# Graph attention in a four-layer GNN: scores spread over the lanes by one matmul a tile, and a step between TensorE and its readers

## The chip, the cores and the metric

One core of a Trainium2 chip. The metric is the time of one execution in device microseconds; each time shown is one run, and the median of three is the kernel's time.

## The reference

Four graph layers follow each other over 6250 nodes, each with a residual. The change lies in the first one, an attention over 200,000 edges in four heads of 32 (sorted by `dst`):

```python
a = einsum('ehd,ehd->eh', q[src], k[dst]) / sqrt(D)      # a score per edge and head
m = segment_max(a, dst)                                  # per node and head
ex = exp(a - m[dst])
agg = segment_sum(v[src] * (ex / segment_sum(ex, dst)[dst])[:, :, None], dst)
```

The layers behind it (relations, sums over neighbours) are not touched.

## The kernel before

`attention_pass` holds five hand-written programs, one per engine (`sync`, `gpsimd`, `scalar`, `tensor`, `vector`), that run side by side and meet only at semaphores. The edges are cut into tiles of 128, one edge per lane; four tiles (`GT`) are a group, and there are 416 groups. Edges are sorted by their node, so a tile falls into one window of 128 nodes, and a 0/1 matrix `hot` (edge by node) moves values between edges and nodes as a matmul. The softmax is a running one: each window keeps its maximum so far (`top`) and its sums (`acc`), and a new maximum fades the sums first.

One group passes through these stations:

- POOL (GpSimd) issues four indirect DMAs that fetch the query and value rows of the group's edges into a ring of 8 (`st.gather`, L816), then three that scatter records for a later layer (L911; not related to attention). It may start on the next ring place when the semaphore `s_mix` says that a group's values have been used.
- ACT (ScalarE) builds `hot` from the edge's place (`away` L924, L935) and its complement `cold` (L930). PE (TensorE) turns `hot` (L1002) and ACT copies it to `hot_t` (L950).
- PE fetches the keys of the edges (L980), DVE (VectorE) multiplies them by the queries and adds up 32 columns each (`score`: 128 edges x 4 tiles x 4 heads).
- The scores are spread: PE writes, per tile and head, a 128x128 square in which row = node, column = edge, with the score where the edge belongs to the node and a very negative number elsewhere. `cold` times `none4` gives those (L964); the score is cut into two bf16 parts `s_hi` and `s_lo`, and each is added by a 128x128 matmul of its own (L969), 32 a group. DVE takes the maximum over the columns (`tile_tops`, L1051).
- DVE carries the running maximum on (`running_top`, `new_top` L1074) and how far it rose (`drop`). PE sends the new maximum back to the edges (L991, `top_rows`, signal `s_top_row`). DVE subtracts it from the score (`over_top`, L1092, signal `s_below`), ACT takes the exponential (L942, `s_weight`), DVE multiplies the values by it (`mix`, L1104, `s_mix`), PE adds the values up per node (L1010, `s_product`), and DVE fades the old sums (`fade_sum`, L1039) and adds the new ones (`gather_up`, L1046).

Every program walks over steps; in one step it works on several groups at different stations, as `steps((5, 4, 2, 1))` on PE says: group +5 is turned, +4 gets its keys, +2 is spread, +1 is topped and summed. The order in a step is the order of the code. PE's is keys, first half of the spread, L991, second half, turning, sums. On DVE, `over_top` of a group stands behind `new_top` of the same group with a few accumulations between, so that PE's L991 lies between two neighbouring pieces of DVE's step. All 16 `over_top` columns go through one PSUM strip, `top_rows`.

Of the kernel before, what the change touches and what calls it, by code (L numbers as in the profile page):

```python
# [842 lines left out]
def attention_pass(k):  # L843
# [3 lines left out]
    with ExitStack() as ctx:  # L847
        sb = scratch(k, ctx, "att")
        top = sb("top", [P, W + 1, H])
# [8 lines left out]
        s_hi = sb("s_hi", [P, 2, GT * H], BF16)  # L858
        s_lo = sb("s_lo", [P, 2, GT * H], BF16)
# [12 lines left out]
        top_rows = k.psum[3][:, 256:256 + GT * H]  # L872
        spread = k.banks[:, 4:4 + GT, :]
        flat_src = k.rec["src"].rearrange("p t c -> (p t) c")

        names = ("hot", "chill", "widen", "weight", "fade", "turned", "key", "spread", "top_row", "turn", "mixed_sum", "tops", "acc",
                 "score", "below", "reduce", "mix", "away", "clear", "keys")
        s_hot, s_chill, s_widen, s_weight, s_fade, s_flat, s_key, s_spread, s_top_row, s_turn, s_product, s_top, s_sum, \
            s_score, s_below, s_reduce, s_mix, s_away, s_clear, s_keys = (k.sem(f"s_a_{n}") for n in names)
# [5 lines left out]
        def sync(e):  # L885
            for c in range(BLOCKS):
                if c >= NREC:
                    e.wait_ge(s_sum, 2 * GT * (c - NREC + 1) * RG)
# [27 lines left out]
        def scalar(e):  # L916
            for g5, g3, g1 in steps((5, 3, 1)):
                if g5 is not None:

                    e.wait_ge(*st.loaded(g5))  # L920
                    if g5 >= 1:
                        e.wait_ge(s_hot, g5)
                    for t in range(GT):
                        i = e.activation(away[:, t, :], col[:, :], ACT.Abs, bias=st.rows(g5, LOC, LOC + 1)[:, t, :], scale=-1.0)  # L924
                    i.then_inc(s_away, 1)
                if g3 is not None:
                    e.wait_ge(s_hot, g3 + 1)
                    if g3 >= 2:
                        e.wait_ge(s_spread, 2 * (g3 - 1))
                    e.activation(cold[:, g3 % 2, :, :], hot[:, g3 % 8, :, :], ACT.Copy, bias=1.0, scale=-1.0).then_inc(s_chill, 1)  # L930
                if g5 is not None:
                    e.wait_ge(s_away, g5 + 1)
                    if g5 >= 8:
                        e.wait_ge(s_product, g5 - 7)
                    e.activation(hot[:, g5 % 8, :, :], away[:, :, :], ACT.Relu, bias=k.ones[:, 0:1], scale=-1.0).then_inc(s_hot, 1)  # L935
                if g1 is not None:
                    e.wait_ge(s_hot, g1 + 1)
                    if g1 >= 2:
                        e.wait_ge(s_product, g1 - 1)
                    e.copy(hot_f[:, g1 % 2, :, :], hot[:, g1 % 8, :, :]).then_inc(s_widen, 1)  # L940
                    e.wait_ge(s_below, g1 + 1)
                    e.activation(mixed[g1 % 2][:, :, :, D], over_top[:, g1 % 2, :].rearrange("p (t h) -> p t h", t=GT),  # L942
                                 ACT.Exp).then_inc(s_weight, 1)
                    e.wait_ge(s_top, (GT + 2) * (g1 + 1))
                    e.activation(drop[:, g1 % 4, :, :], drop[:, g1 % 4, :, :], ACT.Exp).then_inc(s_fade, 1)
                if g5 is not None:
                    e.wait_ge(s_turn, g5 + 1)
                    if g5 >= 4:
                        e.wait_ge(s_top_row, g5 - 3)
                    e.copy(hot_t[:, g5 % 4, :, :], turned).then_inc(s_flat, 1)  # L950

        def tensor(e):
            e.wait_ge(s_keys, 16)
            e.wait_ge(s_clear, 1)

            def spreads(g, half):
                b = g % 2
                if half == 0:
                    e.wait_ge(s_score, 4 * (g + 1))
# [12 lines left out]

            for g5, g4, g2, g1 in steps((5, 4, 2, 1)):
                if g4 is not None:
                    at = windows_of(e, win, g4 * GT, GT)
                    e.wait_ge(s_flat, g4 + 1)
                    if g4 >= 1:
                        e.wait_ge(s_score, 4 * (g4 - 1) + 1)
                    for t in range(GT):
                        i = e.matmul(key_rows[:, t, :], hot_t[:, g4 % 4, t, :], keys[:, bass.ds(at[t], 1), :].rearrange("p a f -> p (a f)"),  # L980
                                     start=True, stop=True)
                    i.then_inc(s_key, 1)
                if g2 is not None:
                    spreads(g2, 0)
                if g1 is not None:
                    e.wait_ge(s_top, (GT + 2) * g1 + GT + 1)
                    e.wait_ge(s_flat, min(g1 + 4, GROUPS))
                    if g1 >= 1:
                        e.wait_ge(s_below, g1)
                    for t in range(GT):  # L990
                        i = e.matmul(top_rows[:, t * H:(t + 1) * H], hot_t[:, g1 % 4, t, :], new_top[:, g1 % 2, t, :], start=True, stop=True)  # L991
                    i.then_inc(s_top_row, 1)
                if g2 is not None:
                    spreads(g2, 1)
                if g5 is not None:
                    e.wait_ge(s_hot, g5 + 1)
                    if g5 >= 4:
                        e.wait_ge(s_below, g5 - 3)
                    if g5 >= 1:
                        e.wait_ge(s_flat, g5)  # L1000
                    for t in range(GT):
                        i = e.transpose(turned[:, t, :], hot[:, g5 % 8, t, :], k.ident_b[:, :])  # L1002
                    i.then_inc(s_turn, 1)
# [9 lines left out]
        def vector(e):  # L1013
# [4 lines left out]
            e.wait_ge(s_clear, 3)  # L1018

            def running_top(g, t):  # L1020
                if t == 0:
                    at[g] = windows_of(e, win, g * GT, GT)
                    e.wait_ge(s_reduce, 2 * (g + 1))
                    if g >= 2:
                        e.wait_ge(s_fade, g - 1)
# [28 lines left out]
            for g4, g3, g2, g1, g0 in steps((4, 3, 2, 1, 0)):  # L1054
                if g1 is not None:
                    running_top(g1, 0)
                if g0 is not None:
                    fade_sum(g0, 0)
                if g1 is not None:
                    running_top(g1, 1)  # L1060
                if g3 is not None:
                    e.wait_ge(s_score, 4 * g3 + 1)
                    e.tensor_reduce(score[:, g3 % 4, :], qk[:, :, :].rearrange("p t (h d) -> p (t h) d", h=H), AX, ALU.add).then_inc(s_score, 1)
                if g1 is not None:
                    running_top(g1, 2)
                if g0 is not None:
                    gather_up(g0, 0)
                if g1 is not None:
                    running_top(g1, 3)
                if g0 is not None:  # L1070
                    fade_sum(g0, 1)
                if g1 is not None:
                    e.wait_ge(s_top, (GT + 2) * g1 + GT)
                    e.tensor_tensor(new_top[:, g1 % 2, :, :], old_top[:, g1 % 2, :, :], tile_top[:, g1 % 2, :, :], ALU.max).then_inc(s_top, 1)  # L1074
                if g3 is not None:
                    e.wait_ge(s_score, 4 * g3 + 2)
                    if g3 >= 2:
                        e.wait_ge(s_spread, 2 * (g3 - 1))
                    e.tensor_copy(s_hi[:, g3 % 2, :], score[:, g3 % 4, :]).then_inc(s_score, 1)
                if g0 is not None:  # L1080
                    gather_up(g0, 1)
                if g1 is not None:
                    e.wait_ge(s_top, (GT + 2) * g1 + GT + 1)
                    e.tensor_tensor(drop[:, g1 % 4, :, :], old_top[:, g1 % 2, :, :], new_top[:, g1 % 2, :, :], ALU.subtract).then_inc(s_top, 1)
                if g3 is not None:
                    e.wait_ge(s_score, 4 * g3 + 3)
                    e.tensor_tensor(s_lo[:, g3 % 2, :], score[:, g3 % 4, :], s_hi[:, g3 % 2, :], ALU.subtract).then_inc(s_score, 1)
                if g0 is not None:
                    fade_sum(g0, 2)
# [3 lines left out]
                if g0 is not None:  # L1093
# [961 lines left out]
```

## Time and profile before

| what | value |
|---|---|
| runs, us | 19215.93, 19220.76, 19126.16 |
| median, us | 19215.93 |
| profiled execution, its own time, us | 19229.84 |
| its span, us | 19228.1 |
| mean granted clock of TensorE | 0.633 |
| attention pass in the span, us | 3125 to 8548 |
| groups in the pass | 416 |

The span is the time from the first to the last instruction of the profiled execution; 1.7 us of its own time lie around it. A timeline row gives start, duration, engine, line, operation, output and input, and in brackets how long the engine had been idle before it and whose signal ended that.

### The profile page before, as it was taken

The numbers are of one execution on the slowest core, as the hardware profiler recorded it, in microseconds if no ns is written. First come the engines' busy times: TensorE is split into PE (matmuls) and PEld (weight loads), VectorE is DVE, ScalarE is ACT, GpSimd is POOL, SyncE is SP. The second block draws the span as 40 slices with busy tenths as digits, with TensorE's granted clock in tenths as the row PEclk, the third lists the DMA queues.
The fourth block names the chain that finished last, engine by engine and source line by source line (L and its number), as shares of the span: only waits on it lengthen the run. The fifth ranks groups of instructions, "written<-read, shape, count | busy, mean of one in ns | idle before, by whom it ended". The sixth has DMA issues, their size and how long they took to land. (4 is left out here: it accounts for less than half of the span.)

```text
span 19228.1 us, 209784 instructions
## 1 busy us (share of the span) xinstructions
PE 9643.6 (50%) x56575; PEld 7368.7 (38%) x56575; DVE 9689.9 (50%) x34050; ACT 2766.5 (14%) x7303; POOL 11174.6 (58%) x11501
## 2 busy tenths in 40 slices
PE   4165444666666666653555555555533333433333
PEld 1011112555555555541344444444432333322223
DVE  4177665555555555553555555666653333422233
ACT  0000111222222222222211111111110000200000
POOL 4714665555555555554466666666656666466666
PEclk6576666777777777776655555555555555655555
DMA  2001112111111111122211111222222222311212
GB/s 67 10 1 33 46 44 60 48 49 49 48 49 49 48 49 49 48 64 72 82 49 49 50 49 50 53 53 53 53 58 54 54 54 54 102 50 50 51 50 58
DMA packets 677229, 988.29 MB, mean 51 GB/s; under 512 B 232313, under 2 KB 475762, under 8 KB 675954
## 3 DMA queue, kind: packets, MB, share of 16 engines
q0 software_dynamic: 392896, 680.65, 13.8%
q1 hardware_dynamic: 283186, 294.20, 5.0%
q8 instruction: 493, 8.08, 0.2%
q14 instruction: 654, 5.36, 0.1%
HBM read 795.17 MB, written 178.86 MB: 51 GB/s over the span
## 5 line engine op out<-in xcount | busy, mean ns | idle before, releaser
L816 POOL DMA_INDIRECT far_att<-table_qv,recs_att x1664 | 1598.3, 961 | 2161.3 <-DVE mix_att L1104 1748.2
L1750 DVE TENSOR_TENSOR acc<-banks,acc 128x128 f32 x3328 | 965.2, 290 | 3280.2 <-remote 2411.4
L695 POOL DMA_INDIRECT rec_dst<-stage_dst_sort,row_dst_sort x1563 | 1564.1, 1001 | 1525.1 <-ACT stage_dst_sort L630 835.2
L816 POOL DMA_INDIRECT far_rel_dst<-table_xw,recs_rel_dst x1664 | 1586.1, 953 | 1148.2 <-issue 447.4
L816 POOL DMA_INDIRECT far_sum_dst<-table_h,recs_dst x1664 | 1636.3, 983 | 819.6 <-issue 487.2
L816 POOL DMA_INDIRECT far_sum_src<-table_h,recs_src x1664 | 1628.8, 979 | 825.9 <-issue 481.0
L816 POOL DMA_INDIRECT far_rel_src<-table_xw,recs_rel_src x1664 | 1599.1, 961 | 872.6 <-issue 449.7
L1573 DVE TENSOR_TENSOR acc<-banks,acc 128x128 f32 x3328 | 965.2, 290 | 1699.3 <-remote 1175.8
L1708 PE MATMUL banks<-far_sum_src,hot_sum_src 128*128 128x128 f32 x3328 | 794.8, 399 | 1506.7 <-DVE hot_sum_src L1741 678.1
L1708 PE MATMUL banks<-far_sum_dst,hot_sum_dst 128*128 128x128 f32 x3328 | 774.9, 386 | 1482.8 <-DVE hot_sum_dst L1741 686.0
L911 POOL DMA_INDIRECT rec_src<-moved_att,row_src x1248 | 1219.5, 977 | 397.0 <-issue 380.1
L1010 PE MATMUL banks<-mix_att,hot_f_att 128*128 128x140 f32 x3328 | 908.2, 454 | 854.8 <-DVE acc L1046 854.2
L1708 PEld LDWEIGHTS banks<-far_sum_src,hot_sum_src 128*128 128x128 f32 x3328 | 670.5, 291 | 1632.4 <-issue 862.0
L1708 PEld LDWEIGHTS banks<-far_sum_dst,hot_sum_dst 128*128 128x128 f32 x3328 | 647.4, 280 | 1614.0 <-issue 812.1
L969 PE MATMUL banks<-ident_b,s_lo_att 128*128 128x128 bf16 x6656 | 1094.7, 232 | 301.8 <-issue 298.4
L1092 DVE TENSOR_TENSOR over_top_att<-score_att,banks 128x16 f32<-128x16 f32 x416 | 71.1, 171 | 2323.2 <-remote 2309.0
L969 PE MATMUL banks<-ident_b,s_hi_att 128*128 128x128 bf16 x6656 | 1084.7, 234 | 150.1 <-issue 147.0
L1010 PEld LDWEIGHTS banks<-mix_att,hot_f_att 128*128 128x128 f32 x3328 | 782.1, 327 | 925.4 <-DVE mix_att L1104 925.4
L1051 DVE TENSOR_REDUCE tile_top_att<-banks 128x8 f32<-128x1024 f32 x832 | 1011.4, 1216 | 59.3 <-remote 31.7
L1499 PE MATMUL banks<-far_rel_dst,hot_s_rel_dst 128*128 128x128 f32 x3328 | 838.5, 432 | 116.7 <-issue 97.7
L969 PEld LDWEIGHTS banks<-ident_b,s_lo_att 128*128 128x128 bf16 x6656 | 704.5, 106 | 498.3 <-issue 348.0
L1499 PE MATMUL banks<-far_rel_src,hot_s_rel_src 128*128 128x128 f32 x3328 | 828.4, 428 | 121.5 <-issue 100.3
(338 smaller groups left out, 22947.2 us busy)
## 6 DMA issues: line engine op xcount, KB each, us to landing
table_xw<-xw_rel_tables SPq DMA_DIRECT2D x98, 512.0 KB
far_att<-table_qv,recs_att POOLq DMA_INDIRECT x1664
far_rel_dst<-table_xw,recs_rel_dst POOLq DMA_INDIRECT x1664
far_rel_src<-table_xw,recs_rel_src POOLq DMA_INDIRECT x1664
far_sum_src<-table_h,recs_src POOLq DMA_INDIRECT x1664
far_sum_dst<-table_h,recs_dst POOLq DMA_INDIRECT x1664
rec_dst<-stage_dst_sort,row_dst_sort POOLq DMA_INDIRECT x1563
rec_src<-moved_att,row_src POOLq DMA_INDIRECT x1248
```

Source lines behind the costliest of these rows:

```text
L695: e.indirect_dma_start(out=flat_dst, out_offset=bass.IndirectOffsetOnAxis(ap=row["dst"][:, c + i:c + i + 1], axis=0), in_=stage["dst"][:, ...
L816: e.indirect_dma_start(out=self.far[:, g % RING, t, :], out_offset=None, in_=table, in_offset=bass.IndirectOffsetOnAxis(ap=index, axis=0)) ...
L911: e.indirect_dma_start(out=flat_src, out_offset=bass.IndirectOffsetOnAxis(ap=k.row_src[:, t:t + 1], axis=0), in_=moved[:, b, i, :], in_off ...
L969: i = e.matmul(spread[:, t, h * P:(h + 1) * P], s[:, b, c:c + 1].to_broadcast([P, P]), k.ident_b[:, :], start=False, stop=(h == H - 1 and ...
L1010: i = e.matmul(sums[t], hot_f[:, g1 % 2, t, :], mix[:, g1 % 2, t, :], start=True, stop=True)
L1051: e.tensor_reduce(tile_top[:, g % 2, t:t + 2, :].rearrange("p t h -> p (t h)"), spread[:, t:t + 2, :].rearrange("p t (h n) -> p (t h) n", ...
L1092: e.tensor_tensor(over_top[:, g1 % 2, :], score[:, g1 % 4, :], top_rows, ALU.subtract).then_inc(s_below, 1)
L1499: i = e.matmul(sums[g0 % 3][:, t, :], hot_s[:, g0 % 4, t, :], st.far[:, g0 % RING, t, :], start=True, stop=True)
L1573: e.tensor_tensor(acc[:, bass.ds(at[t], 1), :], sums[g0 % 3][:, t:t + 1, :], acc[:, bass.ds(at[t], 1), :], ALU.add).then_inc(k.s_sum, 1)
L1708: i = e.matmul(sums[g % 4][:, t, :], hot[:, g % HOT, t, :], st.far[:, g % RING, t, :], start=True, stop=True)
L1750: e.tensor_tensor(acc[:, bass.ds(at[t], 1), :], sums[g0 % 4][:, t:t + 1, :], acc[:, bass.ds(at[t], 1), :], ALU.add).then_inc(k.s_sum, 1)
```

## The change

The scores take another way into the spread. DVE writes both bf16 parts side by side into one block `split` (128 edges x 32: tile, part, head). One PE matmul against the identity transposes the block into 32 rows of 128 (`flipped`, L993). ACT copies these rows four times, once per head, each time scaled by `head_of`, which is 1 on the rows of that head and 0 elsewhere (`rows`, L939, 32 x 512). For each tile one matmul of `chosen` (1 on the eight rows of the tile) with `rows` adds all four heads and both parts at once (L973, 512 columns). So 32 matmuls of 128 columns become one transposition and four of 512, and ACT has four more copies. `chosen`, `head_of` and `tile_of` are made once, before the first group.

The order of the steps is new on all engines: a result of PE is read by ACT or DVE in the step behind, not in the one that made it. PE's step waits at its head for DVE's `over_top` and ACT's `rows` and `hot_t`, then turns (L986), spreads both halves, transposes the scores, fetches keys (L997), sends the tops (L1003) and sums (L1011). The pipeline is two steps longer. POOL's permission to fetch comes from `s_below` (`over_top`) instead of `s_mix`, and the place in the ring stays safe because the credit is counted one group later; SyncE's permission to load records comes from `s_mix` instead of the accumulated sums.

```diff
 def gpsimd(e):
                 if g >= RING:
-                    e.wait_ge(s_mix, g - RING + 1)
+                    e.wait_ge(s_below, g - RING + 2)
                 st.gather(e, g, k.table_qv, IDX)
...
 def scalar(e):
+            for g7, g5, g4, g3, g1 in steps((7, 5, 4, 3, 1)):
...
+                if g3 is not None:
+                    for h in range(H):
+                        i = e.activation(rows[:, g3 % 2, h * P:(h + 1) * P], flipped, ACT.Copy, scale=head_of[:, h:h + 1])
+                    i.then_inc(s_rows, 1)
...
 def tensor(e):
                 for t in (2 * half, 2 * half + 1):
-                    e.matmul(spread[:, t, :], cold[:, b, t, :], k.none4[:, :, :].rearrange("p h n -> p (h n)"),
-                             start=True, stop=False, skip_group_check=True)
-                    for h in range(H):
-                        c = t * H + h
-                        for s in (s_hi, s_lo):
-                            i = e.matmul(spread[:, t, h * P:(h + 1) * P], s[:, b, c:c + 1].to_broadcast([P, P]), k.ident_b[:, :],
-                                         start=False, stop=(h == H - 1 and s is s_lo), skip_group_check=True)
+                    e.matmul(spread[:, t, :], cold[:, b, t, :], k.none4[:, :, :].rearrange("p h n -> p (h n)"), start=True, stop=False)
+                    i = e.matmul(spread[:, t, :], chosen[:, t, :], rows[:, b, :], start=False, stop=True)
                 i.then_inc(s_spread, 1)
 
-            for g5, g4, g2, g1 in steps((5, 4, 2, 1)):
+            for g6, g5, g4, g3, g2, g1 in steps((6, 5, 4, 3, 2, 1)):
+                if g5 is not None:
+                    e.wait_ge(s_flat, g5 + 1)
+                if g3 is not None:
+                    e.wait_ge(s_rows, g3 + 1)
+                if g1 is not None:
+                    e.wait_ge(s_below, g1 + 1)
+                if g6 is not None:
...
+                        i = e.transpose(turned[:, t, :], hot[:, g6 % 8, t, :], k.ident_b[:, :])
...
+                if g3 is not None:
+                    spreads(g3, 0)
+                    spreads(g3, 1)
                 if g4 is not None:
...
+                    e.wait_ge(s_score, 4 * (g4 + 1))
+                    e.transpose(flipped, split[:, g4 % 2, :], k.ident_b[:, :]).then_inc(s_flip, 1)
...
 def vector(e):
+            for g4, g2, g1, g0 in steps((4, 2, 1, 0)):
                 if g1 is not None:
                     e.wait_ge(s_top_row, g1 + 1)
                     e.tensor_tensor(over_top[:, g1 % 2, :], score[:, g1 % 4, :], top_rows, ALU.subtract).then_inc(s_below, 1)
```

DVE where `over_top` stands, before (`s_a_...` are the semaphores; `s_a_tops` is `s_top`, `s_a_acc` is `s_sum`, `s_a_top_row` comes from PE's L991):

```order
L1074 TENSOR_TENSOR new_top_att<-old_top_att,tile_top_att 128x16 [waits s_a_tops]
L1079 CAST s_hi_att<-score_att 128x16 [waits s_a_spread,s_a_score]
L1046 TENSOR_TENSOR acc<-acc,banks 128x140 [waits s_a_acc]
L1084 TENSOR_TENSOR drop_att<-old_top_att,new_top_att 128x16 [waits s_a_tops]
L1087 TENSOR_TENSOR s_lo_att<-score_att,s_hi_att 128x16 [waits s_a_score]
L1039 ISA [waits s_a_acc]
L1039 TENSOR_TENSOR acc<-acc,drop_att 128x132
L1092 TENSOR_TENSOR over_top_att<-score_att,banks 128x16 [waits s_a_top_row]
L1046 TENSOR_TENSOR acc<-acc,banks 128x140 [waits s_a_acc]
L1051 TENSOR_REDUCE tile_top_att<-banks 128x8 [waits s_a_spread]
```

and after:

```order
L1049 TENSOR_TENSOR acc<-acc,banks 128x140 [waits s_a_acc]
L1060 TENSOR_TENSOR over_top_att<-score_att,banks 128x16 [waits s_a_top_row]
L1066 TENSOR_TENSOR qk_att<-far_att,banks 128x512 [waits s_a_score,s_ring7,s_a_key]
L1054 TENSOR_REDUCE tile_top_att<-banks 128x8 [waits s_a_spread]
L1070 TENSOR_TENSOR mix_att<-col,recs_att 128x4x8
L1072 TENSOR_TENSOR mix_att<-far_att,mix_att 128x4x4x32 [waits s_a_weight]
L1076 TENSOR_REDUCE score_att<-qk_att 128x16 [waits s_a_score]
L1054 TENSOR_REDUCE tile_top_att<-banks 128x8 [waits s_a_spread]
```

`over_top` (L1092, now L1060) stood seven rows behind `new_top`; now it opens the step, and the multiplication by the keys, a half of `tile_tops` and `mix` (L1072) follow it.

PE from L991 on, before (of each piece of the spread the first rows):

```order
L991 MATMUL banks<-new_top_att,hot_t_att 128x4 [waits s_a_below,s_a_turned,s_a_tops]
L991 MATMUL banks<-new_top_att,hot_t_att 128x4 x3
L964 MATMUL banks<-none,cold_att 128x512 [waits s_a_reduce]
L969 MATMUL banks<-ident_b,s_hi_att 128x128
L969 MATMUL banks<-ident_b,s_lo_att 128x128
```

and after, the end of one step and the head of the next:

```order
L1003 MATMUL banks<-new_top_att,hot_t_att 128x4 [waits s_a_tops]
L1003 MATMUL banks<-new_top_att,hot_t_att 128x4 x3
L1011 MATMUL banks<-mix_att,hot_f_att 128x140 [waits s_a_acc,s_a_widen,s_a_mix]
L1011 MATMUL banks<-mix_att,hot_f_att 128x140 x3
L986 MATMUL banks<-ident_b,hot_att 128x128 [waits s_a_below,s_a_hot,s_a_rows,s_a_turned]
L986 MATMUL banks<-ident_b,hot_att 128x128 x3
L972 MATMUL banks<-none,cold_att 128x512 [waits s_a_reduce,s_a_chill]
L973 MATMUL banks<-rows_att,chosen_att 128x512
```

L991 had 16 matmuls of L969 ahead and 16 behind it; the tops (now L1003) stand behind the whole spread, ahead of the sums (L1011) alone, and the step's head wait is on L986. Further into the step, at the end of the spread (`TENSOR_LOAD` and `ISA` fetch and set a window's address):

```order
L972 MATMUL banks<-none,cold_att 128x512
L973 MATMUL banks<-rows_att,chosen_att 128x512
L993 MATMUL banks<-ident_b,split_att 32x128 [waits s_a_score]
L97 TENSOR_LOAD win_dst
L997 ISA
L997 MATMUL banks<-x,hot_t_att 128x128
```

The transposition of the scores (L993) stands between the spread of one group and the keys of another, and its semaphore wait is on `score`, the last of the parts that DVE cuts.

## Rows read from the trace of the kernel before

**Rows 1.** The page, busy us and share of the span.

```profile
PE 9643.6 (50%) x56575; PEld 7368.7 (38%) x56575; DVE 9689.9 (50%) x34050; ACT 2766.5 (14%) x7303; POOL 11174.6 (58%) x11501
```

**Rows 2.** By stretch: length, busy us per engine (records), granted clock, DMA share.

```profile
5000.00:6000.00 1000.00, 668.30 (x4956) 567.46 (x4954) 556.75 (x2100) 290.08 (x780) 525.88 (x544) 0.76 0.18 48
```

**Rows 3.** Waits, 3225 to 8500 us: total us, times, longest us.

```profile
ACT mix_att L942 <- DVE over_top_att L1092: 3656.0, 411, 9.6
DVE over_top_att L1092 <- remote: 2309.0, 408, 6.3
POOL far_att L816 <- DVE mix_att L1104: 1748.2, 407, 16.9
```

**Rows 4.** Timeline of DVE over one group: start, duration, idle before, releaser.

```profile
5015.96 0.17 DVE L1092 TENSOR_TENSOR over_top_att<-score_att,banks 128x16 f32<-128x16 f32 x1 [5.42 <-remote]
...
5017.69 0.68 DVE L1104 TENSOR_TENSOR mix_att<-far_att,mix_att 128x512 f32<-128x512 f32 x1
...
5022.23 0.17 DVE L1074 TENSOR_TENSOR new_top_att<-old_top_att,tile_top_att 128x16 f32<-128x16 f32 x1
...
5022.83 0.29 DVE L1039 TENSOR_TENSOR acc<-acc,drop_att 128x132 f32 x1
...
5028.72 0.17 DVE L1092 TENSOR_TENSOR over_top_att<-score_att,banks 128x16 f32<-128x16 f32 x1 [5.59 <-remote]
```

**Rows 5.** Timeline of POOL, first and last of seven issues of that group.

```profile
5018.65 0.97 POOL L816 DMA_INDIRECT far_att<-table_qv,recs_att  x1 [4.18 <-DVE mix_att L1104]
...
5026.28 0.96 POOL L911 DMA_INDIRECT rec_src<-moved_att,row_src  x1 [0.30 <-issue]
```

**Rows 6.** Timeline of PE over the same group.

```profile
5020.73 1.92 PE L980 MATMUL banks<-x,hot_t_att 128*128 x8
5022.44 0.63 PE L964 MATMUL banks<-none,cold_att 128*128 128x512 bf16 x1
5022.86 0.31 PE L969 MATMUL banks<-ident_b,s_hi_att 128*128 128x128 bf16 x1
...
5024.50 1.01 PE L991 MATMUL banks<-new_top_att,hot_t_att 128*128 128x4 f32 x8
5025.37 0.38 PE L964 MATMUL banks<-none,cold_att 128*128 128x512 bf16 x1
...
5027.15 0.22 PE L969 MATMUL banks<-ident_b,s_lo_att 128*128 128x128 bf16 x1 [0.46 <-issue]
...
5028.99 0.38 PE L1002 MATMUL banks<-ident_b,hot_att 128*128 128x128 bf16 x4 [1.51 <-issue]
```

**Rows 7.** Timeline of POOL, PE and DVE where the pass ends.

```profile
8475.12 0.96 POOL L911 DMA_INDIRECT rec_src<-moved_att,row_src  x1 [0.30 <-issue]
...
8477.54 0.17 DVE L1092 TENSOR_TENSOR over_top_att<-score_att,banks 128x16 f32<-128x16 f32 x1 [5.58 <-remote]
...
8485.86 1.01 PE L991 MATMUL banks<-new_top_att,hot_t_att 128*128 128x4 f32 x8
...
8486.91 0.17 DVE L1092 TENSOR_TENSOR over_top_att<-score_att,banks 128x16 f32<-128x16 f32 x1 [2.20 <-PE banks L991]
```

**Rows 8.** Stretches inside rows 6, columns as in rows 2.

```profile
5020.70:5022.60 1.90, 1.90 (x11) 1.83 (x10) 1.90 (x13) 0.00 (x0) 1.29 (x3) 0.50 0.29 93
5024.50:5027.20 2.70, 2.24 (x27) 1.86 (x25) 0.00 (x0) 0.00 (x0) 2.09 (x3) 1.00 0.11 26
```

**Rows 9.** Timeline of ACT at the start of that group.

```profile
5016.16 0.23 ACT L942 ACTIVATE mix_att<-over_top_att 128x16 f32<-128x16 f32 x1 [8.71 <-DVE over_top_att L1092]
...
5016.65 0.59 ACT L950 CAST hot_t_att<-banks 128x512 f32<-128x512 bf16 x1 [0.17 <-PE banks L1002]
5017.13 1.27 ACT L924 ACTIVATE away_att<-col,recs_att 128x128 bf16<-128x128 f32 x4
```

**Rows 10.** Stretch of the relation layer, columns as in rows 2.

```profile
9260.00:11700.00 2440.00, 1270.24 (x8196) 1092.45 (x8196) 1380.58 (x5520) 289.98 (x619) 1583.28 (x1662) 0.52 0.19 49
```

**Rows 11.** Timeline of DVE where the pass starts.

```profile
3220.14 1.23 DVE L1051 TENSOR_REDUCE tile_top_att<-banks 128x8 f32<-128x1024 f32 x1 [31.70 <-remote]
```

More of the change, by code:

```diff
@@ L848, in attention_pass @@
         sb = scratch(k, ctx, "att")
+        PARTS = 2 * GT * H
         top = sb("top", [P, W + 1, H])
@@ L916, in scalar @@
         def scalar(e):
-            for g5, g3, g1 in steps((5, 3, 1)):
-                if g5 is not None:
[L920 to L935, printed above, removed]
+            e.wait_ge(s_clear, 5)
@@ L936, in scalar @@
+            for g7, g5, g4, g3, g1 in steps((7, 5, 4, 3, 1)):
+                if g1 is not None:
+                    e.wait_ge(s_below, g1 + 1)
+                elif g3 is not None:
+                    e.wait_ge(s_flip, g3 + 1)
+                elif g5 is not None:
+                    e.wait_ge(s_turn, g5 + 1)
+                if g5 is not None:
+                    e.copy(hot_t[:, g5 % 4, :, :], turned).then_inc(s_flat, 1)
                 if g1 is not None:
-                    e.wait_ge(s_hot, g1 + 1)
@@ L942, in scalar @@
-                    e.activation(mixed[g1 % 2][:, :, :, D], over_top[:, g1 % 2, :].rearrange("p (t h) -> p t h", t=GT),
-                                 ACT.Exp).then_inc(s_weight, 1)
                     e.wait_ge(s_top, (GT + 2) * (g1 + 1))
                     e.activation(drop[:, g1 % 4, :, :], drop[:, g1 % 4, :, :], ACT.Exp).then_inc(s_fade, 1)
[L946 to L950, printed above, removed]
+                if g7 is not None:
+                    e.wait_ge(*st.loaded(g7))
+                    if g7 >= 1:
+                        e.wait_ge(s_hot, g7)
+                    for t in range(GT):
+                        i = e.activation(away[:, t, :], col[:, :], ACT.Abs, bias=st.rows(g7, LOC, LOC + 1)[:, t, :], scale=-1.0)
+                    i.then_inc(s_away, 1)
@@ new lines, in scalar @@
+                if g4 is not None:
+                    e.wait_ge(s_hot, g4 + 1)
+                    e.activation(cold[:, g4 % 2, :, :], hot[:, g4 % 8, :, :], ACT.Copy, bias=1.0, scale=-1.0).then_inc(s_chill, 1)
+                if g7 is not None:
+                    e.wait_ge(s_away, g7 + 1)
+                    if g7 >= 8:
+                        e.wait_ge(s_widen, g7 - 7)
+                    e.activation(hot[:, g7 % 8, :, :], away[:, :, :], ACT.Relu, bias=k.ones[:, 0:1], scale=-1.0).then_inc(s_hot, 1)
@@ L983, in tensor @@
                 if g2 is not None:
[L984 to L989, printed above, removed]
+                    e.wait_ge(s_top, (GT + 2) * g2 + GT + 1)
                     for t in range(GT):
-                        i = e.matmul(top_rows[:, t * H:(t + 1) * H], hot_t[:, g1 % 4, t, :], new_top[:, g1 % 2, t, :], start=True, stop=True)
+                        i = e.matmul(top_rows[:, t * H:(t + 1) * H], hot_t[:, g2 % 4, t, :], new_top[:, g2 % 2, t, :], start=True, stop=True)
                     i.then_inc(s_top_row, 1)
[L993 to L1003, printed above, removed]
                 if g1 is not None:
@@ L1115, in vector @@
                     e.tensor_tensor(qk[:, :, :], st.far[:, g4 % RING, :, 0:F], key_rows, ALU.mult).then_inc(s_score, 1)
+                if g2 is not None:
+                    tile_tops(g2, 0)
+                if g1 is not None:
+                    e.tensor_tensor(mix[:, g1 % 2, :, HD:], over(col[:, 0:R], GT), st.rows(g1, TYP, TYP + 1).to_broadcast([P, GT, R]), ALU.is_equal)
+                    e.wait_ge(s_weight, g1 + 1)
+                    e.tensor_tensor(mixed[g1 % 2][:, :, :, 0:D], st.far[:, g1 % RING, :, F:2 * F].rearrange("p t (h d) -> p t h d", h=H),
+                                    mixed[g1 % 2][:, :, :, D:D1].to_broadcast([P, GT, H, D]), ALU.mult).then_inc(s_mix, 1)
@@ new lines, in vector @@
+                if g4 is not None:
+                    e.wait_ge(s_score, 4 * g4 + 1)
+                    e.tensor_reduce(score[:, g4 % 4, :], qk[:, :, :].rearrange("p t (h d) -> p (t h) d", h=H), AX, ALU.add).then_inc(s_score, 1)
+                if g2 is not None:
+                    tile_tops(g2, 1)
+                    running_top(g2, 0)
+                if g4 is not None:
+                    e.wait_ge(s_score, 4 * g4 + 2)
+                    if g4 == 2:
+                        e.wait_ge(s_flip, 1)
+                    e.tensor_copy(halves(g4 % 2, 0), by_tile(score[:, g4 % 4, :])).then_inc(s_score, 1)
@@ new lines, in vector @@
+                if g2 is not None:
+                    running_top(g2, 1)
+                if g4 is not None:
+                    e.wait_ge(s_score, 4 * g4 + 3)
+                    e.tensor_tensor(halves(g4 % 2, 1), by_tile(score[:, g4 % 4, :]), halves(g4 % 2, 0), ALU.subtract).then_inc(s_score, 1)
+                if g2 is not None:
+                    running_top(g2, 2)
+                if g0 is not None:
+                    fade_sum(g0, 0)
+                if g2 is not None:
+                    running_top(g2, 3)
@@ new lines, in vector @@
+                if g0 is not None:
+                    gather_up(g0, 0)
+                if g2 is not None:
+                    e.wait_ge(s_top, (GT + 2) * g2 + GT)
+                    e.tensor_tensor(new_top[:, g2 % 2, :, :], old_top[:, g2 % 2, :, :], tile_top[:, g2 % 2, :, :], ALU.max).then_inc(s_top, 1)
+                if g0 is not None:
+                    fade_sum(g0, 1)
+                if g2 is not None:
+                    e.wait_ge(s_top, (GT + 2) * g2 + GT + 1)
+                    e.tensor_tensor(drop[:, g2 % 4, :, :], old_top[:, g2 % 2, :, :], new_top[:, g2 % 2, :, :], ALU.subtract).then_inc(s_top, 1)
@@ L1117, in attention_pass @@
+                if g0 is not None:
+                    gather_up(g0, 1)
+                    for t in (2, 3):
+                        fade_sum(g0, t)
+                        gather_up(g0, t)
         with k.nc.Block() as block:
```

97 lines of the change are left out of this document (27 added, 70 removed).

## The prediction

> **What bounds the kernel now.** The totals come first: no engine is near full; POOL has most, 58% of the span [rows 1]. In a stretch inside the attention pass 78 groups take 1000 us, 12.82 us each, and PE works 8.57, DVE 7.14, ACT 3.72 of them (busy time over 78) [rows 2]. So no engine's work bounds the pass; a round of waits does. The list of waits names its stations: DVE's `over_top` waits 408 times, 2309 us, for a "remote" signal (L1092 waits for PE's tops, L991), ACT's exponential waits for `over_top`, and POOL waits 407 times for `mix` [rows 3].
>
> The timelines put one round together. `over_top` starts at 5015.96; ACT's exponential [rows 9] and DVE's order put `mix` at 5017.69, which ends .68 later, 18.37 [rows 4]. POOL's batch of seven starts .28 behind that, at 18.65, and ends at 26.28 + .96 = 27.24, so it lasts 8.59 [rows 5]. The next `over_top` starts at 28.72, 1.48 behind the batch [rows 4]: one round is 12.76 = 2.69 + 8.59 + 1.48.
>
> Why does `over_top` start 1.48 behind POOL's batch, when it waits for PE alone? By PE's rows L991 began at 5024.50 and ended at 25.51, 3.2 before its reader went; PE itself shows gaps in the same place (matmuls at 27.15, then a gap of 1.51 to 28.99) [rows 6]. Where the pass ends POOL has nothing left after 8476.08, and there L991 ends at 8486.87 and `over_top` starts .04 later; that round takes 9.37 (8486.91 less 8477.54) [rows 7]. So while POOL issues indirect DMAs, PE's answer reaches DVE only after the batch; without them it comes at once. What holds it I can't see in these rows; that the release goes with the end of the batch I take from both.
>
> On this point the Trainium skill (Perfetto Trace Analysis, "Per-instruction lifecycle") says that TensorE's reported end is an estimate, and that its semaphore goes out once PSUM has acknowledged the writes. The trace agrees in that reader and record stand 3.2 us apart here. Going by the record ends, the forecast would be that of the second case below, 17,640; going by the reader's start it is 18,300.
>
> **The change, part by part.** T0 is the start of `over_top`.
>
> *POOL's credit.* POOL waited for `mix`; it now waits for `over_top`. Its first issue comes at T0 + .17 (`over_top` itself) + .28 (as from `mix` to POOL before) = T0 + .45, and was T0 + 2.69. The fetched rows are needed steps later, so they hide in the ring of 8. Gain 2.24 a round, if the release keeps its distance to the batch.
>
> *PE's spread.* 32 matmuls of .22 to .31 a group go; four of 512 columns, a transposition and nothing else come in. A 512-column matmul takes .63 at the lower clock, .42 of it before the next starts, and .38 at the higher [rows 6]; granted clock .50 and 1.00 of full speed, that is 1.2 and 2.4 GHz [rows 8]. The four new ones have 32 rows to contract, which no row shows; by the columns I take them as equal to L964, and half of it (.21) is the other end. This lies off the round as long as the tops are sent before the batch has ended.
>
> *ACT's rows.* Four copies of 32x128 out of PSUM. No row shows them; the nearest are L924, four of 128 columns in 1.27, .32 each (out of SBUF), and the copy of 128x512 out of PSUM, .59 [rows 9]. I take .32, by the 128 columns; ends .23 (the exponential of 16 columns) and .59. ACT rises from 3.72 to about 5.0 a group, 6.1 at the upper end, and stays hidden. It now copies `hot_t` ahead of the exponential (.59 more); between `over_top` and `mix` DVE has a multiplication of .7 and a `tile_tops` of 1.2 to do, which covers that. Uncovered it costs POOL nothing either, as the credit no longer hangs on `mix`.
>
> *The chain inside a step.* PE's head waits for ACT: .17 + .03 + .59 + .23 + 4 x .32 = T0 + 2.3 (3.4 at .59 each). Turning takes .4 to .6, the first half of the spread 4 x .42 at most: T0 + 4.5. The second half waits for DVE's second `tile_tops`, at about T0 + 4.4 (.17, two of 1.23 [rows 11], and three operations taken as .6, a bit under `mix`). It ends at T0 + 6.1, the transposition (.3) and the keys (1.92 at the lower clock [rows 6, 8]) at T0 + 8.3. `new_top` is there earlier: of DVE's 7.14 only `drop` and seven of eight accumulations (.17 to .29 each [rows 4]) stand behind it, so about T0 + 5.8. The tops take 1.01 [rows 6]: T0 + 9.3. With all of it at the higher clock it is T0 + 7.5 (4.4 + .9 + .2 + about 1.0 + 1.0); with the dearer ACT copies the second half ends at T0 + 7.4 (3.4 + .6 + 8 x .42) and the tops at T0 + 10.6. The next `over_top` needs these tops, so on this path "one step between" holds for the spread, the rows and the keys, not for the tops. The batch ends at T0 + .45 + 8.59 = 9.04, and its release comes at T0 + 10.52, behind all of these but the last.
>
> The Trainium skill (TensorE: Matmul & The Clock Gate, "HAM oscillation") warns that idle gaps between bursts bring TensorE back to its lower clock, and the new step has a gap at its head. The trace agrees: .50 after the head gap, 1.00 later in the group [rows 8]. By the rule alone the chain would be the 9.3 instead of 7.5; the sum below is the same by both.
>
> *DVE, SP, setup, depth.* DVE does the same operations in another order (two halves cut into one block instead of two tiles): 0. SP's loads may start earlier by a few us and are wanted many groups later: 0. Four small operations ahead of the loop: under 2 us. Two more steps fill the pipeline, up to 2 x 10.5 = 21; against it the start of the pass has a `tile_tops` that waits 31.70 [rows 11], which the new order may shorten. I take 0 of -32 to +21.
>
> **Sum.** 10.52 in place of 12.76 is 2.24 x 408 rounds = 914. 19,229.8 (the profiled execution's own time) less 914 is 18,316; the median of the runs is 13.9 below that execution, so 18,302, said as 18,300. Its own range: a release .9 earlier or later, 18,000 to 18,650.
>
> **Rivals.**
>
> *The signal is not held any more.* PE has 27 matmuls fewer a group, and most of its readers are a step away; if nothing is held, POOL bounds: a batch and .30 to the next issue [rows 5], 8.89 a round, 3.87 x 408 = 1579 less: 17,640. With PE's chain at 9.3 + .1 it is 3.36 x 408 = 1371, 17,850. POOL need not be so fast: in the relation layer, where it is busiest, 1662 issues take 2440 us, 1.47 each [rows 10], seven 10.28, and that gives 2.48 x 408 = 1012, 18,200. For it speaks the end of the pass [rows 7], against it that all 408 rounds wait [rows 3].
>
> *The sums are held instead (the other side).* PE's last work in a step is L1011, and DVE's `gather_up` waits for it in the middle of its step, ahead of `new_top`. If that signal comes only with the release, T0 + 10.52, then `gather_up` and `new_top` (.4) and the tops (1.0 and .1) follow behind it: T0 + 12.0, 18,920. It turns into a loss when the release comes over .76 later, that is later than T0 + 11.28. The longest wait of `over_top` is 6.3 against 5.59 usual, .7 later, and tops at the lower clock cost about 1.0 more: 13.7 a round, .94 x 408 = 384 more: 19,600. Against it: before, `over_top` is the one large wait of DVE on PE in the list [rows 3].
>
> *It does not do what it says.* `over_top` still needs the tops of the step before; if the round is not POOL's but PE's and the release only keeps company with the batch, moving the credit brings nothing: 12.8 a round, 19,200.
>
> **How the numbers follow.** Held as before, .50; not held, .27; the sums held, .13 (about half of it a loss); nothing changes, .05; anything else, .05. The range runs from POOL's bound, 17,650, to 18,850, a bit under the third case, and leaves out 2 in 10. Faster by over 0.5%: .50 + .27 + .06 + .04 = .87; within 0.5%, .07; slower by over 0.5%, .06. Half a per cent is the distance between the runs shown (19,126 to 19,221), and so about what can be told from no change.
>
> **What would show it.** In the new trace POOL's first issue stands .45 behind `over_top` and its releaser is `over_top`; the period is about 10.5; `over_top` (L1060) still waits for a remote signal some 1.5 behind the batch. If the period is 8.9 to 9.5 and the batches touch, the second case holds. If DVE waits at L1049 for L1011, the third. I am wrong in size if the batch itself gets longer than 8.59, or if ACT's copies (L939) take .6 and PE's tops end behind the batch.

## The result

The changed kernel takes 18,301.8 us (median of 8 runs, 18,274 to 18,312), the kernel before 19,208.4 (8 runs, 19,126 to 19,225): ratio 0.953 (95% interval 0.952 to 0.955). Forecast were 18,300 and a range of 17,650 to 18,850. The pass got shorter by as much as was said, but most rounds are not held up where the forecast put it. The page and three views of the profile after, first the busy times:

```profile
PE 10169.1 (56%) x45343; PEld 6891.8 (38%) x45343; DVE 9981.7 (55%) x34053; ACT 3138.6 (17%) x8967; POOL 11222.1 (61%) x11501
```

The stretch of [rows 2], columns as there:

```profile
5000.00:6000.00 1000.00, 923.14 (x3485) 575.44 (x3484) 738.68 (x2540) 434.36 (x1320) 650.14 (x659) 0.56 0.21 58
```

PE is busy 92% of the time, where it was 67%, though it has 27 matmuls fewer a group, and its granted clock fell from 0.76 to 0.56. The waits, 3225 to 7600 us (compare [rows 3]):

```profile
ACT hot_t_att L932 <- DVE over_top_att L1060: 2473.5, 411, 7.7
POOL far_att L816 <- DVE over_top_att L1060: 787.4, 407, 20.3
DVE over_top_att L1060 <- PE banks L1003: 529.5, 321, 2.3
DVE over_top_att L1060 <- remote: 155.4, 90, 2.1
```

`over_top` waits 685 us in all, where it waited 2309, and most waits are now ended by PE's tops as they finish. Two rounds side by side, of the timeline of all engines:

```profile
4298.36 0.17 DVE L1060 TENSOR_TENSOR over_top_att<-score_att,banks 128x16 f32<-128x16 f32 x1 [1.95 <-PE banks L1003]
4298.80 0.97 POOL L816 DMA_INDIRECT far_att<-table_qv,recs_att  x1 [1.63 <-DVE over_top_att L1060]
4299.16 1.09 ACT L939 ACTIVATE rows_att<-banks,head_of_att 32x128 bf16<-32x128 bf16 x4
4300.73 0.63 PE L972 MATMUL banks<-none,cold_att 128*128 128x512 bf16 x1
4301.30 0.60 PE L973 MATMUL banks<-rows_att,chosen_att 32*128 32x512 bf16 x1
4301.83 0.61 PE L972 MATMUL banks<-none,cold_att 128*128 128x512 bf16 x1
4302.37 0.60 PE L973 MATMUL banks<-rows_att,chosen_att 32*128 32x512 bf16 x1
...
4305.27 2.08 PE L997 MATMUL banks<-x,hot_t_att 128*128 x8
4306.54 0.96 POOL L917 DMA_INDIRECT rec_src<-moved_att,row_src  x1 [0.30 <-issue]
4307.13 1.71 PE L1003 MATMUL banks<-new_top_att,hot_t_att 128*128 128x4 f32 x8
4308.88 0.17 DVE L1060 TENSOR_TENSOR over_top_att<-score_att,banks 128x16 f32<-128x16 f32 x1 [1.62 <-PE banks L1003]
...
4315.73 0.95 PE L1003 MATMUL banks<-new_top_att,hot_t_att 128*128 128x4 f32 x8
4317.06 0.96 POOL L917 DMA_INDIRECT rec_src<-moved_att,row_src  x1 [0.30 <-issue]
4319.36 0.17 DVE L1060 TENSOR_TENSOR over_top_att<-score_att,banks 128x16 f32<-128x16 f32 x1 [1.58 <-remote]
```

The first round (4298.36 to 4308.88, 10.52) is PE's: the tops end at 4308.84 and `over_top` follows .04 later; the eight 512-column matmuls start .54 apart (the first two .57), and the tops take 1.71. In the second (to 4319.36, 10.48) PE got its higher clock in mid-spread, the tops end at 4316.68, and `over_top` still comes only 1.34 behind POOL's batch (4318.02). Of the pass's 415 rounds 256 are like the first (`over_top` under .3 behind the tops), 90 like the second (over 1.5), 69 between; the median round is 10.52 for the first and 10.51 for the second kind (10.97 for those between). So two limits lie on the same value. That the first one is PE's own shows where POOL has run out of work (last batch ends at 7559.59):

```profile
7558.63 0.96 POOL L917 DMA_INDIRECT rec_src<-moved_att,row_src  x1 [0.30 <-issue]
...
7560.98 0.17 DVE L1060 TENSOR_TENSOR over_top_att<-score_att,banks 128x16 f32<-128x16 f32 x1 [1.62 <-PE banks L1003]
7569.76 1.71 PE L1003 MATMUL banks<-new_top_att,hot_t_att 128*128 128x4 f32 x8
7571.50 0.17 DVE L1060 TENSOR_TENSOR over_top_att<-score_att,banks 128x16 f32<-128x16 f32 x1 [1.63 <-PE banks L1003]
```

That last round as a stretch:

```profile
7560.98:7571.50 10.52, 10.52 (x38) 6.57 (x39) 7.83 (x27) 4.61 (x14) 0.00 (x0) 0.50 0.01 2
```

The round stays at 10.52 without any POOL work beside it, and PE is busy all through it; in [rows 7] the round had fallen to 9.37 there.

### The profile page after: what moved, and what is told of

Same layout as the page of the kernel before. It is cut to its first block and busy times, and to the rows that moved or that the text cites. A ratio compares the mean times of both kernels' runs of the same rounds, so it can differ in the third digit from the quotient of the medians.

```text
span 18298.3 us, 186923 instructions
## 1 busy us (share of the span) xinstructions
PE 10169.1 (56%) x45343; PEld 6891.8 (38%) x45343; DVE 9981.7 (55%) x34053; ACT 3138.6 (17%) x8967; POOL 11222.1 (61%) x11501
## 5 line engine op out<-in xcount | busy, mean ns | idle before, releaser
L972 PE MATMUL banks<-none,cold_att 128*128 128x512 bf16 x1664 | 962.9, 579 | 39.7 <-issue 25.6
L973 PE MATMUL banks<-rows_att,chosen_att 32*128 32x512 bf16 x1664 | 934.3, 561 | 0.0
L1011 PE MATMUL banks<-mix_att,hot_f_att 128*128 128x140 f32 x3328 | 843.5, 428 | 106.0 <-DVE acc L1049 58.8
L453 DVE COPY_PREDICATED slot_sort<-mark_sort,banks 128x489 f32<-128x489 int16 (+1 forms) x784 | 465.7, 594 | 675.8 <-remote 605.0
L1494 PEld LDWEIGHTS banks<-far_rel_dst,hot_s_rel_dst 128*128 128x128 f32 x3328 | 740.9, 327 | 181.6 <-DVE share_rel_dst L1557 136.6
L1494 PEld LDWEIGHTS banks<-far_rel_src,hot_s_rel_src 128*128 128x128 f32 x3328 | 734.0, 324 | 184.9 <-DVE share_rel_src L1557 124.7
```

The lines of the kernel that those rows point to most:

```text
L453: e.copy_predicated(slot[:, c:c + m], mark[:, (i * U + u) % 5, 0:m].bitcast(I16), k.psum[4 + u % 4][:, 0:m]).then_inc(s_slot, 1)
L973: i = e.matmul(spread[:, t, :], chosen[:, t, :], rows[:, b, :], start=False, stop=True)
L1011: i = e.matmul(sums[t], hot_f[:, g1 % 2, t, :], mix[:, g1 % 2, t, :], start=True, stop=True)
L1494: i = e.matmul(sums[g0 % 3][:, t, :], hot_s[:, g0 % 4, t, :], st.far[:, g0 % RING, t, :], start=True, stop=True)
```

## The experiments

Theory A is the forecast's: TensorE's signal reaches DVE only behind POOL's batch, so the round is set by where the batch starts and how many issues it has. Theory B: the round is a chain of work of PE, and POOL only keeps company. Ratios are to the kernel before in the same set of runs; the sets ran on chips that differ by about 1% (19,175 for it in the first, 19,412 and 19,349 in the second and third), so ratios are compared, not times. Round lengths are medians over the pass.

**One line alone.** The kernel before with one line changed (from here on the one-line kernel):

```diff
-                    e.wait_ge(s_mix, g - RING + 1)
+                    e.wait_ge(s_below, g - RING + 2)
```

> The kernel before with one line changed: POOL's credit comes from over_top instead of mix. Theory A (while POOL issues, the tops reach DVE only about 1.4 us behind the end of its batch): the batch starts .45 instead of 2.69 behind over_top, the round falls from 12.76 to 10.5, 18,310 us in all, as much as the whole change gave. Theory B (PE's own chain of work sets the round, and POOL only keeps company): the round stays at 12.8, 19,210 us.

18,324 us, ratio 0.9555 (0.9535 to 0.9575), round 10.65: the credit by itself gives nearly the whole gain (4.5% of 4.7%, and the intervals overlap), with the old spread and the old order. Its timeline:

```profile
5003.27 0.17 DVE L1092 TENSOR_TENSOR over_top_att<-score_att,banks 128x16 f32<-128x16 f32 x1 [3.40 <-PE banks L991]
...
5003.72 0.97 POOL L816 DMA_INDIRECT far_att<-table_qv,recs_att  x1 [1.99 <-DVE over_top_att L1092]
...
5011.39 0.96 POOL L911 DMA_INDIRECT rec_src<-moved_att,row_src  x1 [0.30 <-issue]
5013.86 0.17 DVE L1092 TENSOR_TENSOR over_top_att<-score_att,banks 128x16 f32<-128x16 f32 x1 [3.37 <-PE banks L991]
```

First issue .45 behind `over_top`, batch 8.63, release 1.51 behind it: 10.59, by the same three terms as the forecast's sum (.45, 8.59 and 1.48).

**The rest alone.** The changed kernel with that line turned back.

> The changed kernel with the credit back on mix. mix ends 2.63 behind over_top, so POOL's batch starts about 2.9 behind it instead of .95. Theory A: the round grows to 2.9 + 8.7 + 1.4 = 13.0, in all about 19,300 us. Theory B (the chain from over_top through ACT's rows, the spread, the keys and the tops at TensorE's lower clock takes 10.52): POOL's batch is off the path, the round stays at 10.5 and the time at 18,300 us.

18,759 us, ratio 0.9782 (0.9761 to 0.9803), mean round 11.9: between both. Some 160 rounds of 12.8 to 13.0, as A said, stand beside 96 of 10.5, B's number, 89 of 11.4 and 56 of 12.1. Two of them:

```profile
3301.73 0.17 DVE L1060 TENSOR_TENSOR over_top_att<-score_att,banks 128x16 f32<-128x16 f32 x1 [3.90 <-remote]
...
3305.15 0.97 POOL L816 DMA_INDIRECT far_att<-table_qv,recs_att  x1 [4.73 <-DVE mix_att L1072]
...
3310.51 1.71 PE L1003 MATMUL banks<-new_top_att,hot_t_att 128*128 128x4 f32 x8
3311.59 0.97 POOL L917 DMA_INDIRECT rec_src<-moved_att,row_src  x1 [0.31 <-issue]
3312.25 0.17 DVE L1060 TENSOR_TENSOR over_top_att<-score_att,banks 128x16 f32<-128x16 f32 x1 [1.62 <-PE banks L1003]
3312.87 0.96 POOL L917 DMA_INDIRECT rec_src<-moved_att,row_src  x1 [0.30 <-issue]
...
3322.78 0.96 POOL L917 DMA_INDIRECT rec_src<-moved_att,row_src  x1 [0.30 <-issue]
3325.17 0.17 DVE L1060 TENSOR_TENSOR over_top_att<-score_att,banks 128x16 f32<-128x16 f32 x1 [4.02 <-remote]
```

In the first the tops end at 3312.22 and are read at once, in the middle of a batch (one more issue follows at 3312.87); in the second the reader waits until 1.43 behind the batch. So A's rule does not hold for every signal: 98 get through at once while the batch still runs, and 90 more come late but ahead of its end. Most of what the layout gains by itself lies in these rounds. The new layout without the credit is worth 2.2%, the credit without the layout 4.5%, both together 4.7%.

**The spread's cost on PE.** First both `cold` matmuls of a half, then both `chosen`; then, in another kernel, `rows` and `chosen` filled up with zeros to 128 rows:

```diff
+                for t in (2 * half, 2 * half + 1):
                     i = e.matmul(spread[:, t, :], chosen[:, t, :], rows[:, b, :], start=False, stop=True)
```

```diff
-        rows = sb("rows", [PARTS, 2, H * P], BF16)
-        chosen = sb("chosen", [PARTS, GT, P], BF16)
+        rows = sb("rows", [P, 2, H * P], BF16)
+        chosen = sb("chosen", [P, GT, P], BF16)
...
+            e.memset(rows[:, :, :], 0.0).then_inc(s_clear, 1)
+            e.memset(chosen[:, :, :], 0.0).then_inc(s_clear, 1)
```

> The changed kernel, in each half of the spread both cold matmuls first and then both chosen matmuls, so that TensorE changes between 128 and 32 contracted rows 4 times a group instead of 8. In the trace after, each of the eight 512-column matmuls takes .537 to the next, .11 more than L964 took at the same clock. If the changes cost the .11, PE's chain gets about .4 shorter, 10.1. Theory B: the round falls to about 10.1, 18,150 us. Theory A: the round stays at 10.4 to 10.5 since POOL's batch holds the tops, 18,260 to 18,300 us. If the .11 is for loading weights, nothing changes on PE.

> The changed kernel with the 32 rows and chosen filled up to 128 rows with zeros, so that all matmuls of the spread contract 128 rows. If the change between 128 and 32 rows costs .11 each time, the spread gets .86 shorter and PE's chain 9.7. Theory B: the round falls to 9.7, 17,970 us. Theory A: 10.4 to 10.5, 18,260 to 18,300 us. If more rows at work also give TensorE its higher clock (before, with 32 matmuls of 128 rows, the granted clock was 0.76, after 0.56), the tops end 2 to 3 us ahead of the release in most rounds, and B gives 9.0 (POOL bounds), 17,700 us, A still 18,260 or more.

18,242 us, ratio 0.9514 (0.9494 to 0.9533), round 10.46; and 18,245 us, ratio 0.9518 (0.9499 to 0.9537), round 10.44. In a stretch of the pass, after and then filled up (columns as in [rows 2]):

```profile
3225.00:7500.00 4275.00, 3923.52 (x14886) 2442.34 (x14885) 3158.03 (x10859) 1856.86 (x5637) 2778.41 (x2816) 0.57 0.21 58
```

```profile
3225.00:7500.00 4275.00, 3161.62 (x14983) 2000.01 (x14981) 3180.50 (x10931) 1869.73 (x5670) 2800.81 (x2835) 0.71 0.21 59
```

And a round of the latter:

```profile
5013.03 0.63 PE L972 MATMUL banks<-none,cold_att 128*128 128x512 bf16 x1
5013.46 0.63 PE L973 MATMUL banks<-rows_att,chosen_att 128*128 128x512 bf16 x1
...
5017.78 0.95 PE L1003 MATMUL banks<-new_top_att,hot_t_att 128*128 128x4 f32 x8
5018.83 0.95 POOL L917 DMA_INDIRECT rec_src<-moved_att,row_src  x1 [0.30 <-issue]
5021.07 0.17 DVE L1062 TENSOR_TENSOR over_top_att<-score_att,banks 128x16 f32<-128x16 f32 x1 [1.52 <-remote]
```

.43 from matmul to matmul at the same clock instead of .54: the .11 is for the change between 128 and 32 contracted rows (in the grouped kernel, with one change for two matmuls, two of 128 rows stand .43 apart, two of 32 rows .40, and .57 lie where 32 follow on 128). PE works 762 us less in the stretch, its tops end 2.0 ahead of `over_top` (median; 2.34 here), and the round shrinks by .08. B would have given 9.7 or less. With PE's chain out of the way, A is what is left.

**The number of issues.** On the kernel with the 128-row spread (from here on the filled-up kernel), the scatters taken out of the loop and issued behind the last group; then four clears of a spare tile by POOL in their place:

```diff
-                for i in range(first, first + MOVE // RG):
...
+            for c in range(MOVES):
```

```diff
+                for i in range(4):
...
+                    e.memset(idle[:, :], 0.0).then_inc(s_idle, 1)
```

> The changed kernel with the 128-row spread (as e4_k128, 18,245 us, round 10.44), and the three scatters of each group taken out of the loop and issued after the last group, 1248 in all. Theory A (POOL's batch of indirect DMAs holds TensorE's signal until about 1.3 us behind its end): the batch shrinks from seven issues to four, 4.8 us, the release would come at .45 + 4.8 + 1.3 = 6.6, and the round falls to what PE's chain takes where POOL is idle, 7.6 to 9.2, taken as 8.8; in all 18,245 - 1.7 x 408 + 1248 x 1.28 = 19,140 us. Theory B (POOL only keeps company): the round stays at 10.4, 19,840 us.

> As e5_late_scatter, and in place of the three scatters POOL clears a spare tile of 128x1024 four times a group, about 4 us of work without a DMA. If POOL's being busy holds TensorE's signal: round back at 10.4 or more, 19,850 us. If only its indirect DMAs do: the round stays as in e5_late_scatter, about 8.8, 19,150 us.

Ratios 0.9986 (0.9976 to 0.9996) and 1.000 (0.999 to 1.001); the scatters come out of the loop at their full price, as meant, but the round is 8.79 in both, where B said 10.4. A stretch of the first, then of the second with a round of it:

```profile
4000.00:6000.00 2000.00, 1496.71 (x8213) 988.28 (x8325) 1742.67 (x6077) 1038.70 (x3153) 866.01 (x901) 0.85 0.22 63
```

```profile
4000.00:6000.00 2000.00, 1494.63 (x8208) 984.16 (x8320) 1751.83 (x6071) 1042.39 (x3150) 1716.22 (x1799) 0.85 0.22 63
```

```profile
5006.52 0.95 POOL L816 DMA_INDIRECT far_att<-table_qv,recs_att  x1 [0.30 <-issue]
5006.65 1.05 PE L1009 MATMUL banks<-new_top_att,hot_t_att 128*128 128x4 f32 x8
5007.47 3.99 POOL L917 MEMSET idle_att<- 128x1024 f32 x4
5008.75 0.16 DVE L1068 TENSOR_TENSOR over_top_att<-score_att,banks 128x16 f32<-128x16 f32 x1
...
5017.53 0.16 DVE L1068 TENSOR_TENSOR over_top_att<-score_att,banks 128x16 f32<-128x16 f32 x1
```

POOL is busy 86% in the second, more than in any other stretch shown, and `over_top` waits for nothing: it follows DVE's work before it without a gap (no bracket in the rows; 8.78 from one to the next), so the 8.79 are DVE's. The signal itself still comes late in the second kernel. The trace also records when a semaphore is raised, and the tops' is raised a median .61 behind the end of the tops and 1.07 behind the last of the four issues, with the clears then running (here at 5008.52, behind 5007.70 and 5007.47); DVE mostly gets to it still later. So the release goes with the end of the indirect DMAs, and POOL's being busy with other work does not hold the tops.

**Six issues in every second group.** `MOVE = 10` for 12; the 208 scatters left over follow those that the next stage issues. On the filled-up kernel and on the one-line kernel:

> The changed kernel with the 128-row spread (e4_k128, ratio 0.952 to the kernel before) and ten scatters per four groups in the attention pass instead of twelve: every second group has six indirect DMAs instead of seven. The 208 scatters that are left over go behind the 315 that the next stage issues anyway; there POOL waits some 280 us for records. Theory A (TensorE's signal comes some 10 us behind the first of seven issues, 1.43 for each): groups with six take about 9.0 to 9.2, those with seven 10.4; 208 x 1.35 = 280 us less, ratio about 0.937. Theory B (the round is not the DMAs'): no change in the pass, ratio 0.952 or more.

> The kernel before with POOL's credit on over_top (e1_old_credit, ratio 0.955) and the same ten scatters per four groups. Theory A: 280 us less as well, ratio about 0.941, if TensorE's old chain with its 32 matmuls stays under 9.1 (it takes 7.6 to 8.6 where POOL is idle at the end of the pass). If the old layout has no room left, the groups with six stay near 10: ratio 0.950.

Ratios 0.9498 (0.9485 to 0.9511) and 0.954 (0.9527 to 0.9553). Four `over_top` of the first kernel; between them POOL issues six, seven and six DMAs:

```profile
5005.49 0.17 DVE L1063 TENSOR_TENSOR over_top_att<-score_att,banks 128x16 f32<-128x16 f32 x1 [1.68 <-remote]
5014.60 0.17 DVE L1063 TENSOR_TENSOR over_top_att<-score_att,banks 128x16 f32<-128x16 f32 x1 [0.20 <-PE banks L1004]
5025.21 0.17 DVE L1063 TENSOR_TENSOR over_top_att<-score_att,banks 128x16 f32<-128x16 f32 x1 [1.47 <-remote]
5034.84 0.17 DVE L1063 TENSOR_TENSOR over_top_att<-score_att,banks 128x16 f32<-128x16 f32 x1 [0.72 <-PE banks L1004]
```

9.11, 10.61, 9.63: a round with one issue less is about 1.3 shorter (medians 9.17 and 9.64 against 10.44 and 10.92 of the same place in the four), as A says. On the one-line kernel it is 1.1 to 1.3 (9.54 and 9.82 against 10.63 and 11.09). The totals (0.937 and 0.941 by A) missed: in the first kernel the 208 were not hidden in the next stage, where POOL's moves took longer by 283 us (774 for 492, busy and idle) and its wait for records fell by 45 only (281 to 235).

**The credit still earlier.** From PE's signal itself, which `over_top` waits for too; on the filled-up kernel and on the kernel before:

```diff
-                    e.wait_ge(s_below, g - RING + 2)
+                    e.wait_ge(s_top_row, g - RING + 2)
```

> e4_k128 with POOL's credit taken from TensorE's own signal of the tops (s_top_row) instead of from over_top, which waits for the same signal. Theory A: the batch starts over_top's own .17 and the way from DVE earlier, .2 to .3 less a round, 10.2; 18,245 - .25 x 408 = 18,140 us. Theory B (PE's chain): unchanged, 18,245 us.

> The kernel before with the same one line: POOL's credit from s_top_row instead of from mix. Theory A: as e1_old_credit (18,324 us, round 10.65) less .2 to .3 a round, 10.4; 18,220 us, which is a little faster than the whole change without its new layout. Theory B: 18,324 us.

Ratios 0.9493 (0.9480 to 0.9506) and 0.9535 (0.9522 to 0.9548); rounds 10.41 and 10.65, against 10.44 and 10.65 without. The batch did start .2 earlier:

```profile
5016.42 0.17 DVE L1062 TENSOR_TENSOR over_top_att<-score_att,banks 128x16 f32<-128x16 f32 x1 [2.04 <-remote]
...
5016.66 0.98 POOL L816 DMA_INDIRECT far_att<-table_qv,recs_att  x1 [1.27 <-remote]
...
5026.87 0.17 DVE L1062 TENSOR_TENSOR over_top_att<-score_att,banks 128x16 f32<-128x16 f32 x1 [1.55 <-remote]
```

.24 behind `over_top` instead of .44, and the release moved away from the batch by about as much (median 1.56 for 1.29). So the release is not simply a fixed time behind the last issue; a miss of A. Of all kernels this one has the lowest ratio, and its interval lies below that of the change (0.9518 to 0.9545); against the filled-up kernel alone (0.9499 to 0.9537) the gain is not clear. And the kernel before with this one line stands level with the whole change.

## Why the prediction was right, and where it was not

- **What bounds the pass** (a round of waits, not an engine): right for the kernel before, shown by the one line that gives 0.9555 with no engine's work changed. That line also refutes the rival by which moving the credit brings nothing.
- **POOL's credit**, -2.24 a round: about right in size. With the one line alone the round is 10.65 for 12.76, 2.11 less, and the first issue stands .45 behind `over_top` (.44 in the changed kernel).
- **The release behind the batch**, 1.48: found at 1.4 to 1.6 with the one line and at 1.0 to 1.4 in those rounds of the changed kernel that wait for it, and it goes by the number of indirect DMAs (7, 6, 4 issues: rounds of 10.4, 9.2 to 9.6, and at most 8.8). As a rule it is too strict: signals got through in mid-batch, and an earlier start gave nothing.
- **The chain inside a step** is the step that failed. The forecast put its end at T0 + 9.3, ahead of the release; it is 10.48, and in 256 of 415 rounds this chain ends last, not the release. Two terms were mis-sized: the 512-column matmuls take .54, not .42, at the lower clock (eight times .11 is .9, for the change between 128 and 32 rows), and the tops take 1.71, not the 1.01 of [rows 6], which stood at the higher clock. The rows came .4 earlier than worked out, and 9.3 + .9 + .7 - .4 is the 10.5 found. Both limits came out at 10.5, so the total hit 18,300 by a sum whose last term was another; that they agree is luck.
- **The clock.** The forecast took the tops at the higher clock, which [rows 8] has in the later part of a group. After, most rounds stay at the lower one from head to tops, while PE is busy 92% of the time. The Trainium skill (TensorE: Matmul & The Clock Gate, "HAM oscillation") puts such a fall down to idle gaps. Here the trace disagrees: in the round from 7560.98 PE has no gap and is granted 0.50, and the filled-up kernel leaves PE idle more (74% busy in its stretch) and is granted 0.71. Why the clock fell stays open.
- **ACT's rows**: four in 1.09, .27 each, within the bounds (.32 taken), the rows ready at T0 + 1.89 for the 2.3 worked out.
- **The layout**: that "one step between" would not reach the tops was right. The sum gives the layout nothing, and beside the credit it gave little (0.9531 for 0.9555, intervals overlapping); without the credit it gives 2.2%, most of it from rounds in which the tops come through in mid-batch, which no term of the forecast has.
- **Rivals.** The unheld signal (8.89 a round) is refuted by the filled-up kernel, whose tops are ready 2 us early and whose round is 10.44. The held sums (T0 + 12) did not show: none of the large waits in the list is for L1011.

## What to carry to other kernels

When a reader starts long after its writer's record has ended, look for what else ends there on any engine, also one that shares no data with either, and move that; here one line did what a new layout was written for. When two limits lie close together, a right total proves neither: take away one at a time. And price a chain from rows at the clock that it will have, not at the one it has.

## What the runs showed of the hardware

TensorE's signal is held back while GpSimd issues indirect DMAs, not by GpSimd's being busy (round 10.44 with seven issues, 8.79 with four and 4 us of clears). It is the signal that is late, not its reader: in the kernel before, the tops' semaphore is raised a median 3.63 behind the end of their record and 1.43 behind the batch, and `over_top` starts .02 later. In the same batches DVE's and ACT's semaphores are raised .01 behind their records. Nor is it that PE only works later than its records say: in the group of [rows 6] three of its signals whose records end at 5024.67, 5025.51 and 5027.48 are raised at 5028.60, 5028.70 and 5028.87, and the 18 matmuls of the second half of the spread do not fit into the last .17.

What in the DMAs holds it stays open. By the kernels' medians the release comes 1.1 to 1.7 us behind the last issue and moves by about 1.3 for each issue, but it does not follow a batch that starts .2 earlier. The clock may have a part in it, which no experiment separates: all 98 signals that came at once in mid-batch belong to rounds at the lower clock (0.50) throughout, and of some 1,800 tops that ran at the higher clock and ended inside a batch, over all kernels, none came at once; but many at the lower clock were held too.

Changing between matmuls of 128 and of 32 contracted rows costs .11 us each time at the lower clock (.54 against .43). The Trainium skill (TensorE: Matmul & The Clock Gate, "Why this matters for your kernels") says that one matmul over 32 rows takes as long as one over 128. The trace nearly agrees, by their durations (.60 and .61) and by the distance of two of a kind in the grouped kernel (.40 and .43); the .11 belongs to the change.
